# First maxima three at a time over three double banks, and another bank order in the attention's ring

**Trace summary.** How to read it: one execution, slowest core, us unless ns; L and a number is a source line. 1 busy time by engine, 2 the same in 40 slices (tenths; PEclk the granted TensorE clock), 3 DMA queues, 4 the chain that set the end, 5 groups by cost and what they waited for, 6 DMA issues and landing times.

```text
span 364.7 us, 6698 instructions
## 1 busy us (share of the span) xinstructions
PE 350.4 (96%) x2515; PEld 237.4 (65%) x2515; DVE 274.2 (75%) x382; ACT 251.1 (69%) x344; POOL 201.0 (55%) x281
## 2 busy tenths in 40 slices
PE   7999998999999999999989999999999999999895
PEld 7879777999999989899953333443444344444233
DVE  3996664644738686856579999999999999999424
ACT  1656764765856556575746787887878978787890
POOL 3104747174383335443253467896888859868530
PEclk9999999999999999999999999999999999999999
DMA  7479978997877467752134233072622518010011
GB/s 244 136 281 322 343 250 281 393 323 259 230 228 210 151 202 197 246 143 79 39 92 129 59 95 84 10 168 61 152 84 70 126 42 212 24 53 11 1 61 58
DMA packets 37052, 56.03 MB, mean 154 GB/s; under 512 B 4238, under 2 KB 23964, under 8 KB 37020
## 3 DMA queue, kind: packets, MB, share of 16 engines
q1 hardware_dynamic: 28528, 34.54, 28.5%
q0 software_dynamic: 7264, 19.87, 20.3%
q10 hardware_dynamic: 1228, 1.19, 1.0%
HBM read 37.37 MB, written 17.83 MB: 151 GB/s over the span
## 4 chain that ended last, share of the span: by engine, by line
PE 81%; DVE 8%; ACT 3%; issue 2%; DMA 2%; POOL 2%; ACTq 0%; SPq 0%; DVEq 0%; POOLq 0%
PE ps L1132 15%; PE ps L1419 14%; PE ps L1134 13%; PE ps L1133 13%; PE ps L1287 10%; PE ps L1401 10%; PE ps L1127 4%; DVE negm L1006 3%; ACT probs L817 2%; DMA acc<-in_L_attn_hidden_states 2%; PE ps L1436 1%; DVE stats L848 1%; POOL acc L603 1%; DVE xT_l L890 1%; DMA xd_even<-slots_scratch 1%
## 5 line engine op out<-in xcount | busy, mean ns | idle before, releaser
L1006 DVE TENSOR_REDUCE negm<-ps 128x2 f32<-128x1024 f32 x128 | 150.0, 1212 | 11.4 <-PE ps L1287 9.9
L817 ACT ACTIVATE probs<-ps 128x1024 f32<-128x1024 f32 x128 | 127.2, 1023 | 30.8 <-PE ps L1401 29.4
L469 POOL TENSOR_TENSOR wo_l<-raw_wo,wo_h 128x1024 fp32r<-128x1024 f32 x16 | 38.4, 2406 | 64.5 <-ACT wo_h L695 64.5
L1419 PE MATMUL ps<-probs,vslot 128*32 128x512 f32 (+1 forms) x584 | 66.7, 528 | 0.3 <-ACT probs L817 0.3
L1287 PE MATMUL ps<-stack 48*128 48x512 f32 x256 | 56.9, 451 | 1.8 <-DVE negm L1006 1.3
L1401 PE MATMUL ps<-stack 50*128 50x512 f32 x256 | 58.2, 461 | 0.4 <-ACT probs L817 0.2
L1032 DVE TENSOR_TENSOR hidden<-g,hidden 128x640 fp32r<-128x640 f32 x28 | 29.4, 1052 | 38.1 <-ACT hidden L772 37.8
L1401 PEld LDWEIGHTS ps<-stack 50*128 50x128 f32 x256 | 23.3, 183 | 42.5 <-DVE negm L1006 20.8
L506 POOL DMA_DIRECT2D stack<-parts_scratch x96 | 48.9, 525 | 0.4 <-PE ps L1134 0.4
L1287 PEld LDWEIGHTS ps<-stack 48*128 48x128 f32 x256 | 23.5, 184 | 27.8 <-ACT probs L817 17.1
L1132 PE MATMUL ps<-xdT_h,wi_h 128*128 128x320 f32 x128 | 40.1, 314 | 0.8 <-DVE xdT_l L953 0.8
(11 more groups left out here) (174 smaller groups left out, 624.3 us busy)
## 6 DMA issues: line engine op xcount, KB each, us to landing
stack<-parts_scratch POOLq DMA_DIRECT2D x96, 128.0 KB, 3.6
raw_wi<-in_L_ffn_wi SPq DMA_DIRECT2D x16, 512.0 KB, 4.6
raw_wo<-in_L_ffn_wo SPq DMA_DIRECT2D x16, 512.0 KB, 4.9
parts_scratch<-parts SPq DMA_DIRECT2D x16, 512.0 KB, 6.5
slots_scratch<-zeros POOLq DMA_DIRECT2D x1, 2560.0 KB, 10.1
acc<-in_L_attn_hidden_states SPq DMA_DIRECT2D x4, 512.0 KB, 5.4
expert_rows_scratch<-y_rows SPq DMA_DIRECT2D x8, 256.0 KB, 2.2
out<-acc SPq DMA_DIRECT2D x3, 512.0 KB, 3.0
```

Source lines behind the costliest of these rows:

```text
L469: pool.tensor_tensor(piece(k, wi_l, wo_l), piece(k, raw_wi, raw_wo), piece(k, wi_h, wo_h).bitcast(F32), ALU.subtract).then_inc(w_lo[k], 1)
L817: act.activation(probs[:, st, HP * pr:HP * pr + HP, :], ps[:, 2 * slot:2 * slot + 2, :], ACT.Exp, scale=SCALE).then_inc(s_exp, 1)
L1006: dve.tensor_reduce(negm[:, g % 2, c:HG * TB:8], ps[:, slot:slot + 2, :], AX_X, ALU.max, negate=True).then_inc(s_red, 1)
L1419: last = pe.matmul(ps[32 * j:32 * j + 32, 6, col], vslot[:, u, st, j, :], probs[:, st, HP * pr + side, col], start=(st == 0), stop=(st == ...
```

**Timings so far.**

| what | value |
| --- | --- |
| median time of 3 runs (lowest to highest) | 368.13 us (366.86 to 368.53) |
| profiled execution, its own time | 366.49 us |
| profiled execution, span | 364.7 us |
| TensorE busy over the span | 350.4 us (96%) |
| VectorE busy over the span | 274.2 us (75%) |
| ScalarE busy over the span | 251.1 us (69%) |
| busy from 140 to 160 us (experts): TensorE, VectorE, ScalarE | 20.00, 14.28, 13.58 us |
| busy from 180 to 200 us (end of the experts): TensorE, VectorE, ScalarE | 18.42, 15.06, 11.21 us |
| busy from 220 to 260 us (attention): TensorE, VectorE, ScalarE | 40.00, 38.33, 32.63 us |
| row-maximum reductions, 128 in all | 150.0 us, 1212 ns each |

**Task.**

```python
xn = layernorm(x)                                    # x: 4 x 512 x 256
# attention, 16 heads of 16
scores = einsum('bthd,bshd->bhts', q, k) * scale
attn = softmax(scores, axis=-1)                      # exp(score - row maximum) / sum
ctx = einsum('bhts,bshd->bthd', attn, v)
# experts: 8, top 1, capacity 320 of 2048 tokens
h = gelu(einsum('ech,ehi->eci', dispatch_data, wi))  # 256 -> 1024
expert_out = einsum('eci,eih->ech', h, wo)           # 1024 -> 256
x = x + attn_out + combine(expert_out)
```

**Patch.** The first maxima are made three at a time, behind output step 4 of experts 3 to 6, and two and two behind steps 3 and 5 of expert 7 (before: two behind each of steps 3 and 6 in experts 3 to 5, two behind step 4 in experts 6 and 7). They go over three double banks (4, 6, 0) and not two, so a tile waits for the reduction three tiles back. Because bank 0 is now used, the next expert's first column tile waits for all reductions so far; before, its third did. VectorE reduces them between its two weight splits, not behind both. The attention's ring takes its double banks in the order 0, 4, 2 and not 0, 2, 4, so the wait for the last expert's output to leave banks 2 and 3 (yT) stands at the ring's third place and not its second.

```diff
--- before.py
+++ after.py
@@ -328,10 +328,15 @@
             lo = half * HALF_ROWS
             return stack[lo:lo + rows, g // GPB % 2, int(is_k), first_pair(g) + 2 * pr, :]
 
-        FIRST_MAX = {3: (3, 6), 4: (3, 6), 5: (3, 6), 6: (4,), 7: (4,)}
-        FIRST_OF = {e: sum(2 * len(FIRST_MAX[i]) for i in FIRST_MAX if i < e) for e in range(E + 1)}
-        FIRST_BANKS = (4, 6)
+        FIRST_MAX = {3: {4: 3}, 4: {4: 3}, 5: {4: 3}, 6: {4: 3}, 7: {3: 2, 5: 2}}
+        FIRST_OF = {e: sum(sum(FIRST_MAX[i].values()) for i in FIRST_MAX if i < e) for e in range(E + 1)}
+        FIRST_BANKS = (4, 6, 0)
         assert FIRST_OF[E] == 16
+
+        def first_bank(n):
+            return FIRST_BANKS[n % 3]
+
+        RING_BANKS = (0, 4, 2)
 
         def wait_used(eng, k, e):
 
@@ -813,8 +818,8 @@
                 if pr == 0 and g > 0:
                     act.wait_ge(s_pv, TB * g + st + 1 - TB)
                 act.wait_ge(s_st, 8 * g + k + 1)
-                slot = place_of_scores(g, k) % 3
-                act.activation(probs[:, st, HP * pr:HP * pr + HP, :], ps[:, 2 * slot:2 * slot + 2, :], ACT.Exp,
+                slot = RING_BANKS[place_of_scores(g, k) % 3]
+                act.activation(probs[:, st, HP * pr:HP * pr + HP, :], ps[:, slot:slot + 2, :], ACT.Exp,
                                scale=SCALE).then_inc(s_exp, 1)
 
             act.wait_ge(s_gl, HALF * E)
@@ -1002,7 +1007,7 @@
                 dve.wait_ge(s_smax, 8 * g + c + 1)
                 if c == 0 and g > 1:
                     dve.wait_ge(s_msplit, g - 1)
-                slot = 2 * (place_of_max(g, c) % 3) if g > 1 else FIRST_BANKS[c % 2]
+                slot = RING_BANKS[place_of_max(g, c) % 3] if g > 1 else first_bank(8 * g + c)
                 dve.tensor_reduce(negm[:, g % 2, c:HG * TB:8], ps[:, slot:slot + 2, :], AX_X, ALU.max,
                                   negate=True).then_inc(s_red, 1)
 
@@ -1036,9 +1041,10 @@
                 if before(e, E - 1):
                     rows_low(e + 1)
                     split_low(0, e + 1)
-                    split_low(1, e + 1)
                 for n in range(FIRST_OF[e], FIRST_OF[e + 1]):
                     reduce_max(*divmod(n, 8))
+                if before(e, E - 1):
+                    split_low(1, e + 1)
 
 
             for e in range(E):
@@ -1292,16 +1298,16 @@
 
                 if n == 0:
                     pe.wait_ge(d_stack[0], 16 * STACK_LOADS)
-                if n > 1:
-                    pe.wait_ge(s_red, n - 1)
-                if n % 2:
+                if n > 2:
+                    pe.wait_ge(s_red, n - 2)
+                if first_bank(n) != SPARE_BANK:
                     pe.wait_ge(s_gelu, HALF * e + HALF)
                     pe.wait_ge(s_gh, HALF * e + HALF)
                 elif e < E - 1:
                     pe.wait_ge(s_xdl, e + 1)
                 else:
                     pe.wait_ge(s_mev, 1)
-                row_maxima(*divmod(n, 8), FIRST_BANKS[n % 2])
+                row_maxima(*divmod(n, 8), first_bank(n))
 
             def turn_back(e):
                 pe.wait_ge(s_yT, e + 1)
@@ -1316,7 +1322,7 @@
                 turn(ps[:, back_bank(e) + 1, 0:P], yT[:, KT * WHOLE:], ident[:]).then_inc(s_yb, 1)
 
             def expert(e):
-                max_at = FIRST_MAX.get(e, ())
+                max_at, n_max = FIRST_MAX.get(e, {}), FIRST_OF[e]
 
 
                 for i in range(FT):
@@ -1325,6 +1331,8 @@
                         pe.wait_ge(w_lo[i // HALF], e + 1)
                     if i == 0 and after(e, 0):
                         pe.wait_ge(s_xdl, e)
+                        if FIRST_OF[e]:
+                            pe.wait_ge(s_red, FIRST_OF[e])
                     if i == 2 and e == 0:
                         pe.wait_ge(s_bias, 1)
                     if i % 2 == 0 and after(n, 1):
@@ -1362,9 +1370,9 @@
                         last.then_inc(s_yhalf, 1)
                     if i == FT - 1:
                         last.then_inc(s_y, 1)
-                    if i in max_at:
-                        for n in range(2):
-                            first_max(FIRST_OF[e] + 2 * max_at.index(i) + n, e)
+                    for _ in range(max_at.get(i, 0)):
+                        first_max(n_max, e)
+                        n_max += 1
 
             for e in range(E):
                 expert(e)
@@ -1377,7 +1385,7 @@
 
             def free_slot(at):
 
-                if at == 1:
+                if at == 2:
                     pe.wait_ge(s_yT, E)
                 if at < 3:
                     return
@@ -1390,7 +1398,7 @@
                     return
                 at = place_of_max(g, c)
                 free_slot(at)
-                row_maxima(g, c, 2 * (at % 3))
+                row_maxima(g, c, RING_BANKS[at % 3])
 
             def scores(g, k):
 
@@ -1398,7 +1406,7 @@
                 at = place_of_scores(g, k)
                 free_slot(at)
                 for half in range(2):
-                    last = pe.matmul(ps[:, 2 * (at % 3) + half, :], head_pair(g, pr, half, True, ROWS)[:, st * P:(st + 1) * P],
+                    last = pe.matmul(ps[:, RING_BANKS[at % 3] + half, :], head_pair(g, pr, half, True, ROWS)[:, st * P:(st + 1) * P],
                                      head_pair(g, pr, half, False, ROWS), start=True, stop=True)
                 last.then_inc(s_st, 1)
 
```

**Predicted.** TensorE was taken to bound the experts, with VectorE 96% busy in the attention. Handover waits of 1.0 us, 0.4 us before the attention, less 0.42 us, with routing operations exposed, gave about 1.0 us later: 369.1 us, between 367.2 and 370.8.

**After the run.** About level: a run takes 0.38% more time than it did.

The kernel became slightly slower: 368.74 us median (368.4 to 369.71, 13 runs) against 367.11 us (366.26 to 368.88, 13 runs) for the kernel before. The ratio is 1.0038, with a 95% interval of 1.0021 to 1.0054. The profiled execution took 368.46 us, its span is 366.7 us (before 366.49 and 364.7). Some runs had a lower mean granted clock and took longer (of the 33 runs of the kernel before in the experiments 11 at 0.995, with 368.32 to 369.04 us, where the 22 at 0.998 or more took 366.17 to 367.39), and the changed kernel had only one of these in 13 (369.71 us): without them the medians are 366.69 and 368.71 us, 2.0 us apart.

A forecast was written before the change was run, and what follows sets the result against it.

The forecast's parts named there:

- the wait per handover: At the next expert's first column tile, TensorE waits some 0.25 us for the third reduction; 1.0 us over four experts.
- The reduction's end: In the expert reckoned, VectorE starts three reductions at 150.9 us, which take 3.5 us and end at 154.4.
- TensorE arrived: At the next expert's head, TensorE was to arrive at 154.62 - 0.43 = 154.2 us.
- the matmuls of the sixteen maxima: In the experts, the sixteen first maxima were to keep their matmuls and reductions, with no saving.
- The wait ahead of the attention: After the last expert, reductions end 3.0 us behind the maxima's place, TensorE's work 2.6 us: a wait of 0.4 us.
- The small routing operations: Before the first ring reduction, about 1.0 us of VectorE work, hidden in idle time before, now directly follows the reduction.
- The yT term: At the ring's start, the new ring order takes away the first ring maximum's 0.42 us wait for yT.
- The slower end: Handovers stall 0.5 us each, later row-maximum transfer adds a microsecond before the second group: 371.0 us; over 0.5% slower: 0.22.
- this lag: In the attention, VectorE is busy 96%, so the steady course's start about 1.0 us later is kept.
- The place between the two splits: In the experts, the second split ends near 155.6 us, wanted only at the fifth column tile, near 158.

**Why the prediction was right, and which term was too small.**

The forecast was 369.1 us, 1.0 us more than before: four waits of 0.25 us at the heads of experts 4 to 7 (the head is an expert's first column tile), plus a wait of 0.4 us ahead of the attention, less 0.42 us for a wait in the attention's ring that was to go. Measured were 368.74 us, 1.6 us more by the medians and 1.9 to 2.0 us in the profiles, and a ratio of 1.0038 (1.0021 to 1.0054). The direction and the mechanism held, and the time lies inside the range. That it came within 0.4 us of the forecast is partly luck: the forecast starts from 368.13 us, the median of 3 runs, where 13 runs of the kernel before give 367.11, and this 1.0 us too much makes up for most of the loss that was forecast too small.

**Main cause: TensorE waits for VectorE's third reduction at the head of experts 4 to 7.** The change lends bank 0 out, so the wait for all reductions moved from an expert's third column tile to its first. In the profile after, TensorE's head of expert 6 is 0.59 us late and the start behind it another 0.08; four such handovers cost 4 x 0.67 = 2.7 us. When only the order of the borrowed banks was changed, so that the head needs the second reduction and not the third, the gaps vanished, the period of an expert (from its reductions to the next expert's) fell from 16.95 to 16.27 us, and the time fell from 368.74 to 365.8 us, below the kernel before (ratio 0.9957, 0.9939 to 0.9975).

**The step that failed is the wait per handover: 0.25 us forecast, 0.67 measured.** The reduction's end was right: 154.4 us forecast, 154.56 measured in a kernel that ran 0.18 us later there. Two things were left out. First, TensorE does not start when the reduction ends: the head came 0.21 us behind it, and the start after that was 0.08 us late. Second, TensorE arrived 0.2 us earlier than reckoned, since the row matmuls of a third maximum cost 0.24 us and not 0.43. This second part lengthens the wait, but costs nothing in the end: the reduction sets the head, and what the wait takes is what the next paragraph's saving gives.

**A saving was missed.** The forecast took the matmuls of the sixteen maxima as equal before and after. But two maxima together cost 0.87 us of TensorE (the matmuls around the group start at 152.73 and 153.89 us before; less two ordinary steps of 0.147), and three together 1.11 us (151.69 - 150.29 - 0.29). Eight groups of two became four of three and two of two: 8 x 0.87 - (4 x 1.11 + 2 x 0.87) = 0.78 us less. With the waits at the heads gone, this is seen: an expert's period is 16.27 us with one group of three, and was 153.52 - 136.63 = 16.89 before the change with two groups of two (experts 4 to 5), 0.62 less, where 2 x 0.87 - 1.11 = 0.63 was to be had.

**The wait ahead of the attention** was forecast at 0.4 us and is 0.69 us of gap, about 0.6 more than the 0.09 before. Here too the reduction's end was right, and the start behind it left out: TensorE was done at 188.10 + 0.15 = 188.25 us, the last reduction ended 0.38 us later (186.27 + 2.36 = 188.63), and the attention's first matmul came another 0.31 us behind that. Moving the last expert's four maxima one step forward took the gap away; of it 0.57 us reached the ring's first reduction, and with both waits gone the time was 365.17 us (ratio 0.9952, 0.9931 to 0.9973). The small routing operations of VectorE, which the forecast saw pushed behind the last reduction, do stand there, but they delay next to nothing: the ring's first reduction starts 0.47 us behind its matmuls (189.24 to 189.71), and 0.54 before (187.25 to 187.79).

**The yT term.** The forecast credited the new ring order with the 0.42 us that the ring's first maximum waited for the last expert's output (yT) to leave its banks. The wait is indeed gone from the profile, but not through the order: with the old order put back into the changed kernel, the ring's first maximum still did not wait, and the time was 368.96 us. The attention starts so late that yT is ready in any case. So the order itself is worth 0.1 us or less in the changed kernel. With both waits gone it may be worth more: there the ring's first maximum started at 186.32 us, and the matmuls that need yT had to wait for it until 186.91. That kernel was not tried with the old order.

**The sum.** To the attention's first matmul (186.32 before, 188.94 after, 2.62 us later): 2.7 of handovers, plus 0.6 of the last wait, less 0.78 of grouping, plus 0.05 by which this profile was later ahead of the maxima, is 2.57. About 0.6 us is caught up at the ring's start, because its first maximum no longer waits (0.93 us behind the first scores before, 0.30 after); the first reduction is 1.92 us late. Against the forecast's 1.0 us, nearly all of the rest is the start behind the reduction at the four heads: with the grouping's saving taken off, a handover costs 0.67 - 0.2 = 0.47 us and not 0.25, which makes 0.9 us of four. The wait ahead of the attention came out 0.2 us dearer than forecast, and the ring's first maximum gained 0.2 us more. The slower end that the forecast had named, 371.0 us (its terms add up to 371.1), had 0.5 us per handover, and this half of it came about; its other half, a further microsecond from a later transfer of the row maxima, did not, as the lag hardly grows behind the ring's start. That VectorE keeps this lag through the attention was forecast and held: 1.97 us at 342.6 us, some 150 us later.

**The place between the two splits** of the next expert's weight was forecast to cost nothing, and costs nothing: with both splits ahead of the reductions again the time was 369.18 us and the period unchanged, since the second split fits into the 1.22 us in which VectorE waits for the row matmuls. For the same reason it gains nothing.

**What to carry to other kernels.**

When a saturated engine lends a buffer to side work, let the buffer that it needs back first be the one filled first: here the same work with two banks swapped in order was worth 2.9 us, more than the whole change had lost. When a slack of a few tenths of a microsecond is worked out between a VectorE result and a TensorE instruction, add the time to release and restart, as the kernel's own trace shows it for the same kind of wait, before calling it free (here 0.3 us at the experts' heads and ahead of the attention, but 0.05 us at a wait inside the ring). And side matmuls are better made in one group than in two, since by the two sizes measured some 0.4 us of a group's time does not depend on how many maxima it holds.

**What the runs showed that was not expected.**

- A group of four 48-row, 512-column matmuls took 0.87 us of TensorE's time and one of six 1.11 us: 0.24 us for two further ones, against 0.147 us for one ordinary 128-row, 320-column matmul, and some 0.4 us for the group as such. The two matmuls of a maximum lie in different halves of the rows. The Trainium skill, in "TensorE: Matmul & The Clock Gate", section "Part 3: Packing small matmuls — row/col tiling", says that matmuls with few rows placed at different row positions of the array run at the same time; the 0.24 us for two agrees with that. One after the other, two matmuls of 512 columns at the pace of the ordinary one would take 2 x 512/320 x 0.147 = 0.47 us (an estimate).
- A wait on VectorE stood in the profile as "issue", with no releaser named. That it was the third reduction was read from its end, 0.21 us ahead, and shown by making it needless. The Trainium skill, in "Perfetto Trace Analysis", section "Identifying Dependency Chains", notes that an instruction that waits for several engines may have extra wait instructions put in front of it; the expert's head does wait for several, but no run here shows that this is why the name is missing.
- The same release was much shorter inside the ring: the maximum at 192.92 us started 0.05 us behind the end of the reduction that it waited for (191.65 + 1.22 = 192.87), and there the profile names VectorE. In the program the expert's head has five waits, two of them behind the wait for the reduction, and the ring's maximum has one. Whether this makes the 0.21 us of the head was not tested.
